# Routing weights of two expert layers spread over the partitions: transfers through memory in place of matmuls and evictions

## The chip, the cores and the metric

The program runs on all 8 cores of one Trainium2 chip, two images of the batch of 16 on each core, with no exchange between cores. The time is that of the slowest core, in microseconds (us) of device time. TensorE (PE) does the matmuls, VectorE (DVE), ScalarE (ACT) and GpSimd (POOL) the elementwise work, SyncE (SP) issues the transfers.

## The reference

A small vision transformer. Tokens h (16 images x 65 tokens x 192) pass a patch embedding, an attention layer, then a block of four pre-norm layers, another attention layer and a last expert layer. In the block of four, layers 1 and 3 add to the dense feed-forward product eight experts, of which each token uses two:

```python
def moe_ffn(x2d, gw, w1, w2):
    logits = x2d @ gw
    vals, idx = jax.lax.top_k(logits, K)
    gsc = jax.nn.softmax(vals, axis=-1)
    cw = jnp.zeros((T, E)).at[jnp.arange(T)[:, None], idx].add(gsc)
    def body(acc, xs):
        w1e, w2e, cwe = xs
        y = gelu(x2d @ w1e) @ w2e
        return (acc + cwe[:, None] * y, None)
    out, _ = jax.lax.scan(body, jnp.zeros_like(x2d), (w1, w2, cw.T))
    return out
```

Here E is 8, K is 2, x2d is T x 192 and the hidden width is 768. cw is the matrix of routing weights: per token and expert the weight with which the expert's output counts, zero for six of the eight.

## The kernel before, in words

**Layout.** Activations lie transposed: features on the 128 partitions, the core's T = 130 tokens along the free dimension. 192 features make one chunk of 128 and one of 64; the hidden width of 768 makes six chunks (FC), three of which (FH) fill a bank of PSUM. All experts are computed for all tokens; the routing weight is multiplied into the hidden activations. As tokens lie on the free dimension, a weight that belongs to a token must be present on all 128 partitions: the tile cwb (128 x 8 x 130) holds it, one row of 130 per expert, the same on each partition.

**Expert layer, TensorE (from line 1614).** `two_up(0)` computes the hidden values of experts 0 and 1 (24 matmuls, with the gates' matmuls among them). Meanwhile DVE and ACT find the best two experts and the softmax of their logits. TensorE transposes the routing weights (line 1681), DVE copies them to cwT (line 1134; experts on the partitions, tokens along the free dimension, repeated every 32 partitions). TensorE computes the dense down product (lines 1685 to 1687, its end counted by f_dn), then spreads: a matmul of a one-row selector `sel` with cwT puts one expert's row of 130 on all 128 partitions (lines 1692 to 1703, six experts), and after `two_up(1)` the last two (lines 1706 to 1708). After that `two_down(0)`, the down products of experts 0 and 1, `two_up(2)`, `two_down(1)`, and so on. `two_down` begins with the low halves (`low`), and waits ahead of each expert's for both of its products.

**The other engines.** ACT evicts the hidden values through Gelu (line 828, two halves per expert) and the spread weights through a copy to cwb (line 818, three evictions: experts 0, 2, 4; 1, 3, 5; 6 and 7). DVE multiplies the first half of each expert's hidden values by cwb (line 1139), POOL the second (line 624), in the order of the experts.

**Weight loads.** SP loads 75 weight matrices in the order of LOADS (lines 73 to 82) into a ring of 20 slots (line 504 on). Load k waits for the last use of load k - 20, in strict order. Around the expert layers the order is:

```python
        for _g in range(E // 2 + 1):
            LOADS += [f"w1_{_l}_{_e}" for _e in range(2 * _g, min(2 * _g + 2, E))]
            LOADS += [f"w2_{_l}_{_e}" for _e in range(2 * _g - 2, 2 * _g) if _e >= 0]
```

While layer 1's experts are computed, SP comes to loads 38 (o2, which waits for the last use of the dense matrix wf1: f_dn), 39 (oc2, waits for the last use of w1_1_0), 40 (wi2, of w1_1_1) and 41 (wf2, of w1_1_2: the end of `two_up(1)`). In layer 3 it comes to 69 (b_o, one transfer, waits for f_dn), 70 (shared, eight transfers), 71 (pair0, three transfers) and 72 (pair1, waits for the last use of w1_3_2). The four transfers of `sel` are issued by SP after load 19, once POOL's memsets are through. The last stage of the kernel uses `sel` too, for another expert layer that the change leaves as it is.

Of the kernel before, what the change touches and what calls it, by code (L numbers as in the profile page):

```python
# [26 lines left out]
T = IMAGES * N  # L27
# [112 lines left out]
def vit_tower(nc, a, out):  # L140
    ctx = ExitStack()
    with ctx:
# [3 lines left out]
        def sem(name):  # L146
            return ctx.enter_context(nc.semaphore(name))

        def count(name, per=1, start=0):
            return Count(sem(name), per, start)  # L150
# [118 lines left out]
        s_sel = sem("s_sel")  # L269
        s_out = sem("s_out")  # L270
        c_mean = sem("c_mean")
        c_sel = sem("c_sel")
        c_mem = sem("c_mem")
        c_eps = sem("c_eps")
        c_cls = sem("c_cls")
# [54 lines left out]
        f_ev0, f_ev1 = count("f_ev0"), count("f_ev1")  # L330
        f_dn = count("f_dn")
        g_log, g_sub, g_exp, g_cw, g_cwt, g_cws = (count(f"g_{x}") for x in ("log", "sub", "exp", "cw", "cwt", "cws"))
        g_bc, g_bev = count("g_bc", 3), count("g_bev", 3)
        e_up, e_act = count("e_up", 2 * E), count("e_act", 2 * E)
        e_muld, e_mulp = count("e_muld", E), count("e_mulp", E)
        e_dn = count("e_dn", E - 1)
# [78 lines left out]
            c = {"q": q_full, "k": k_full, "v": vt_full, "wi": f_up}[name[:-1]]  # L415
            return c.sem, c.at(int(name[-1]), c.per)

        def spread_of(e):

            return e % 2 + 1 if e < 2 * FH else 3  # L420

        def by_chunk(w):

# [18 lines left out]
        NORMED = ((0, 0, NG), (1, 0, NG - 1), (1, NG - 1, NG))  # L442
        R_BANKS = (6, 1, 3)

        block = ctx.enter_context(nc.Block())


        @block.sync
        def _(sp):
# [52 lines left out]
                         src[:, :, D0:D].unsqueeze(2).broadcast_to([128, FC, 2, D1]))]  # L502

            for k, name in enumerate(LOADS):
                if k >= RING:

                    sp.wait_ge(*last_use(k - RING))
                if name == "tok":
                    w = a["weights"][ENTRY["tok"]]
                    sp.dma_start(ring[:, 0, 0:PJ * D // 2], w[:, 0:PJ * D // 2]).then_inc(s_tok, 16)  # L510
                if name == "a_o":
                    sp.wait_ge(c_mean, 3)
                for dst, src in sources(name, ring[:, k % RING, :]):
                    sp.dma_start(dst, src).then_inc(s_w[k % RING], 16)
                if k == 0:
                    sp.dma_start(bw[:, :], a["buckets"]).then_inc(s_bw, 16)
                if k == RING - 1:

                    sp.wait_ge(c_sel, 3)
                    for x in range(HG):  # L520
                        sp.dma_start(sel[x * HP:x * HP + E, :], a["spreads"]).then_inc(s_sel, 16)
            sp.wait_ge(r_res, 1)
# [20 lines left out]
        def _(pool):  # L543
# [5 lines left out]
            pool.iota(iot[:, :, :], [[0, IMAGES], [1, E]], base=0, channel_multiplier=0,  # L549
                      allow_small_or_imprecise_dtypes=True).then_inc(c_mem, 1)  # L550

            pool.memset(cwT[:, :], 0.0).then_inc(c_sel, 1)
            pool.memset(cw_wide[:, :, :], 0.0).then_inc(c_sel, 1)
            pool.memset(sel[:, :], 0.0).then_inc(c_sel, 1)
            pool.wait_ge(s_vec, NVECS)
            for c in range(2):
                pool.tensor_copy(hT[:, c, 0:T:N], vecs("cls", c).broadcast_to([128, IMAGES])).then_inc(c_cls, 1)
# [31 lines left out]
            for layer in range(LAYERS):  # L589
                if layer == 0:  # L590

                    pool.wait_ge(means, 2)
                    pool.memset(PT[:, :, :, :], 0.0)
                if layer:
                    wait(pool, n_u, layer - 1, 4)
                    wait(pool, n_ug, layer, 2)
                else:
                    wait(pool, l_done, 1, 1)
                times_gain("t5_ln2", layer)

                def by_head(u, x, op):

                    h, i = UNITS[u]
                    p = P[:, h, i, :].rearrange("p (h k) -> p h k", h=HB)
                    return pool.tensor_tensor(p, p, x[:, i, h * HB:(h + 1) * HB].unsqueeze(2).broadcast_to([N, HB, N]), op)  # L605

                def subtracted(u):
                    wait(pool, p_max, layer, u + 1)
                    by_head(u, mx, ALU.add).then_inc(p_sub.sem, 1)

                for u in range(4):
                    subtracted(u)
                if layer + 1 < LAYERS:
                    wait(pool, n_u, layer, 2)
                    wait(pool, n_ug, layer, 4)
                    times_gain("t5_ln1", layer + 1)
                if layer in MOE_LAYERS:
                    m = MOE_LAYERS.index(layer)

                    for e in range(E):  # L620
                        wait(pool, g_bev, m, spread_of(e))
                        wait(pool, e_act, m, 2 * e + 2)
                        x = hid[:, slot(e), FH:FC, :]
                        pool.tensor_tensor(x, x, over(cwb[:, e, :], FH), ALU.mult).then_inc(e_mulp.sem, 1)  # L624
# [31 lines left out]
        def _(act):  # L656
# [106 lines left out]
            for layer in range(LAYERS):  # L763
# [40 lines left out]
                else:  # L804
# [3 lines left out]
                    act.activation(gw[:, :, 1:2], gw[:, :, 0:1], ACT.Exp).then_inc(g_exp.sem, 1)  # L808
                    ready(ACT.Gelu)

                    def spread_weights(k):

                        wait(act, g_bc, m, k + 1)
                        if k < 2:
                            dst, x = cwb[:, k:2 * FH:2, :], chunks(bank[:, 6 + k], FH)
                        else:
                            dst, x = cwb[:, 2 * FH:E, :], bank[:, 6:8, 0:T]
                        act.activation(dst, x, ACT.Copy).then_inc(g_bev.sem, 1)

                    for e in range(E):  # L820
                        for s in range(2):
                            wait(act, e_up, m, 2 * e + s + 1)
# [3 lines left out]
                            elif e > 3:  # L826
                                wait(act, e_dn, m, e - 3)
                            act.activation(hid[:, slot(e), s * FH:(s + 1) * FH, :],  # L828
                                           chunks(bank[:, (0, 4)[e % 2] + s], FH), ACT.Gelu).then_inc(e_act.sem, 1)
                        if e != 2 and e < 4:  # L830
                            spread_weights(min(e, 2))
                    ready(ACT.Ln)

            t5_norm(LAYERS, 0)
# [62 lines left out]
        def _(dve):  # L897
# [167 lines left out]
            for layer in range(LAYERS):  # L1065
# [48 lines left out]
                if moe:  # L1114
# [4 lines left out]
                                                       ).then_inc(g_sub.sem, 1))  # L1119

                    wait(dve, g_exp, m, 1)
                    dve.wait_ge(c_sel, 3)
                    dve.tensor_scalar(gw[:, :, 2:3], gw[:, :, 1:2], 1.0, None, ALU.add)
                    for i in range(IMAGES):
                        last = one_hot(i, 1, gw[:, i, 1:2], ALU.mult, m2)
# [7 lines left out]
                    wait(dve, g_cwt, m, 1)  # L1133
                    dve.tensor_copy(cwT[:, :], bank[:, 6, 256:256 + T]).then_inc(g_cws.sem, 1)
                    for e in range(E):
                        wait(dve, g_bev, m, spread_of(e))
                        wait(dve, e_act, m, 2 * e + 1)
                        x = hid[:, slot(e), 0:FH, :]
                        dve.tensor_tensor(x, x, over(cwb[:, e, :], FH), ALU.mult).then_inc(e_muld.sem, 1)  # L1139
# [125 lines left out]
        def _(pe):  # L1265
# [252 lines left out]
            for layer in range(LAYERS):  # L1518
# [166 lines left out]
                dense = blocks(wf, hid[:, DENSE], FC)  # L1685
                chunk1(2, dense, stop=False)
                chunk0(2, dense, stop=False).then_inc(f_dn.sem, 1)
                wait(pe, g_cws, m, 1)
                pe.wait_ge(s_sel, 16 * HG)
                pe.wait_ge(c_sel, 3)  # L1690

                def spread(pair, at):

                    lasts = []
                    for k in range(2):
                        e, r = 2 * pair + k, slice(k * D1, k * D1 + HP)
                        lasts.append(mm(bank[:, 6 + k, at * T:(at + 1) * T], sel[r, e * 128:(e + 1) * 128], cwT[r, :], True, True))
                    return lasts

                for pair in range(FH):  # L1700
                    lasts = spread(pair, pair)
                for last in lasts:
                    last.then_inc(g_bc.sem, 1)
                for g in range(1, E // 2):
                    two_up(g)
                    if g == 1:
                        wait(pe, g_bev, m, 2)
                        spread(FH, 0)[1].then_inc(g_bc.sem, 1)
                    two_down(g - 1)
                two_down(E // 2 - 1)  # L1710

# [184 lines left out]
            last.then_inc(r_cwt, 1)  # L1896
            pe.wait_ge(r_rel, 2)
            chunk1(0, shared, stop=False)
            pe.wait_ge(r_cws, 1)
            for j in range(3):  # L1900
                for q, of in enumerate(HIDDEN):
# [124 lines left out]
```

## Time and profile before

| | |
|---|---|
| median of 3 runs | 261.03 us (261.01 to 261.17) |
| the profiled execution | 260.53 us, span 259.0 us |
| spans of the cores | 257.8 to 259.0 us |
| mean granted clock of TensorE | 0.997 to 1.000 of full speed |
| transfers | 28083 packets, 41.81 MB, 161 GB/s over the span |

The profile is that of the slowest core in one execution. The span runs from the first to the last instruction; the execution's own time is 1.5 us longer, as it also has what lies around the span. A float32 matmul of the program stands as two records, so 24 matmuls show as x48. Matmuls overlap: the start of the next says when TensorE is free, better than the busy time does. "SPq" is SP's queue of transfers: the start and duration of a row are those of the issue, and the landing of the data is told apart.

### The profile page before, as it was taken

Reading aid. Unit: us, or ns where it says so; the run is one execution under the profiler, and the core shown is the slowest. Engines: PE = TensorE matmul, PEld = TensorE weight load, DVE = VectorE, ACT = ScalarE, POOL = GpSimd, SP = SyncE. Lnnn points to the kernel's source line nnn. Section 1 sums busy time; section 2 is a strip of 40 time slices with the busy share of each in tenths; the row PEclk is TensorE's granted clock in tenths of the full one; section 3 lists DMA queues with packets and bytes.
Section 4 is the critical chain, followed back from the end, with each engine's and each line's share of the span. In section 5 each row is a group of like instructions: output and inputs, shape, how many; then the busy total and the mean of one; then the engine's idle time right before and its main releaser. Section 6 shows DMA issues by size and latency. Waiting matters only on the chain.

```text
span 259.0 us, 7680 instructions; the slowest of 8 cores (257.8 to 259.0 us)
## 1 busy us (share of the span) xinstructions
PE 247.6 (96%) x2892; PEld 221.0 (85%) x2892; DVE 110.6 (43%) x280; ACT 103.1 (40%) x264; POOL 57.5 (22%) x80
## 2 busy tenths in 40 slices
PE   7998999999999999999999999999999998999994
PEld 7986988898888999998888988899999985568983
DVE  3436366326635122111752375433123558663451
ACT  2244338332833232222572257235024055675350
POOL 7120233112310333121311131005233450001100
PEclk9999999999999999999999999999999999999999
DMA  6997999999996498898625972524770000000000
GB/s 133 249 240 200 233 298 198 264 372 302 308 343 224 106 248 249 226 257 288 201 77 178 262 222 74 118 68 96 156 232 4 0 4 1 3 0 3 3 4 15
DMA packets 28083, 41.81 MB, mean 161 GB/s; under 512 B 12400, under 2 KB 20208, under 8 KB 28048
## 3 DMA queue, kind: packets, MB, share of 16 engines
q1 hardware_dynamic: 27904, 41.13, 56.5%
q8 instruction: 24, 0.39, 0.6%
q10 hardware_dynamic: 144, 0.20, 0.2%
q14 instruction: 11, 0.09, 0.1%
HBM read 41.22 MB, written 0.10 MB: 160 GB/s over the span
## 4 chain that ended last, share of the span: by engine, by line
PE 85%; ACT 4%; DVE 4%; issue 4%; POOL 1%; DVEq 0%; ACTq 0%; POOLq 0%
PE bank L1267 77%; PE bank L1490 3%; PE bank L1554 2%; PE bank L1774 2%; POOL big L605 1%; DVE big L1035 1%; DVE mx L1042 1%; ACT big L761 1%; ACT big L854 1%; ACT big L890 1%; ACT rstd L663 0%; ACT big L734 0%; DVE xc L1163 0%; ACT rstd L665 0%; ACT kz L721 0%
## 5 line engine op out<-in xcount | busy, mean ns | idle before, releaser
L1267 PE MATMUL bank<-big,ring 128*128 128x130 f32 (+1 forms) x644 | 66.0, 279 | 0.2
L1267 PEld LDWEIGHTS bank<-big,ring 128*128 128x128 f32 (+1 forms) x644 | 59.9, 170 | 4.5 <-issue 2.4
L1267 PE MATMUL bank<-ug,ring 128*128 128x130 f32 (+1 forms) x384 | 39.7, 284 | 0.1
L1267 PEld LDWEIGHTS bank<-ug,ring 128*128 128x128 f32 (+1 forms) x384 | 34.8, 189 | 2.9 <-issue 1.1
L1267 PE MATMUL bank<-xn,ring 128*128 128x130 f32 (+1 forms) x384 | 36.3, 280 | 0.8 <-DVE xn L949 0.8
L1267 PEld LDWEIGHTS bank<-xn,ring 128*128 128x128 f32 (+1 forms) x384 | 33.7, 189 | 2.6 <-issue 1.1
L624 POOL TENSOR_TENSOR big<-big 128x390 f32<-128x390 f32 x16 | 18.1, 1153 | 60.0 <-ACT big L828 30.1
L1139 DVE TENSOR_TENSOR big<-big 128x390 f32<-128x390 f32 x16 | 11.7, 732 | 42.1 <-ACT big L828 33.7
L828 ACT ACTIVATE big<-bank 128x390 f32<-128x390 f32 x32 | 13.5, 502 | 34.0 <-PE bank L1267 34.0
L605 POOL TENSOR_TENSOR big<-big,mx 65x390 f32<-65x390 f32 x16 | 13.4, 835 | 26.2 <-DVE mx L1042 26.2
L586 POOL TENSOR_SCALAR ug_next<-uT,vec 128x130 f32<-128x130 f32 x14 | 8.4, 616 | 43.4 <-DVE ug L1028 40.9
L745 ACT ACTIVATE sq<-uT 128x130 f32<-128x130 f32 x16 | 5.0, 314 | 29.2 <-DVE uT L1018 28.9
L1267 PE MATMUL bank<-big,v 128*64 128x65 f32 (+2 forms) x384 | 15.9, 221 | 0.0
L1267 PEld LDWEIGHTS bank<-big,v 128*64 128x64 f32 (+2 forms) x384 | 14.1, 123 | 1.3
L1267 PE MATMUL bank<-mean_of 128*128 128x128 f32 x68 | 11.7, 331 | 2.3 <-DVE mean_half L907 1.6
L761 ACT ACTIVATE big<-big 65x390 f32<-65x390 f32 x16 | 8.4, 527 | 12.1 <-POOL big L605 11.9
L1267 PEld LDWEIGHTS bank<-mean_of 128*128 128x128 f32 x68 | 10.8, 244 | 2.4 <-issue 2.4
L1080 DVE COPY big<-bank 65x390 f32<-65x390 f32 x16 | 8.9, 557 | 7.3 <-PE bank L1490 7.3
L1267 PE MATMUL bank<-xc,ring 128*128 128x130 f32 (+2 forms) x112 | 11.3, 282 | 0.5 <-DVE xc L1163 0.3
L1035 DVE SCALAR_TENSOR_TENSOR big<-bank,rcol,bias 65x390 f32<-65x390 f32 x16 | 9.8, 615 | 4.1 <-PE bank L1267 4.1
L1267 PE MATMUL bank<-big,ones 128*64 128x195 f32 (+3 forms) x104 | 10.9, 320 | 0.5
L1267 PEld LDWEIGHTS bank<-xc,ring 128*128 128x128 f32 (+2 forms) x112 | 10.0, 181 | 1.5 <-issue 0.9
(214 smaller groups left out, 329.6 us busy)
## 6 DMA issues: line engine op xcount, KB each, us to landing
ring<-in_weights SPq DMA_DIRECT2D x50, 576.0 KB, 7.5
ring<-in_weights SPq DMA_DIRECT2D x19, 384.0 KB, 6.7
ring<-in_weights SPq DMA_DIRECT2D x3, 288.0 KB, 6.7
ring<-in_weights SPq DMA_DIRECT2D x4, 128.0 KB, 5.3
ring<-in_weights SPq DMA_DIRECT2D x1, 480.0 KB, 7.0
ring<-in_weights SPq DMA_DIRECT2D x7, 64.0 KB, 3.9
ring<-in_weights SPq DMA_DIRECT2D x1, 292.0 KB, 2.8
ring<-in_weights SPq DMA_DIRECT2D x6, 48.0 KB, 4.1
```

Of the source, the lines that this page charges most:

```text
L586: pool.tensor_scalar(ug_next[:, c, :], uT[:, c, :], vecs(gain, 2 * layer + c), None, ALU.mult).then_inc(n_next.sem, 1)
L605: return pool.tensor_tensor(p, p, x[:, i, h * HB:(h + 1) * HB].unsqueeze(2).broadcast_to([N, HB, N]), op)
L624: pool.tensor_tensor(x, x, over(cwb[:, e, :], FH), ALU.mult).then_inc(e_mulp.sem, 1)
L761: act.activation(P[:, h, i, :], P[:, h, i, :], ACT.Exp).then_inc(p_exp.sem, 1)
L828: act.activation(hid[:, slot(e), s * FH:(s + 1) * FH, :], chunks(bank[:, (0, 4)[e % 2] + s], FH), ACT.Gelu).then_inc(e_act.sem, 1)
L1035: dve.scalar_tensor_tensor(P[:, h, i, :].rearrange("p (k x) -> p k x", k=2), bank[0:N, 2 * (u % 2):2 * (u % 2) + 2, 0:FH * N], rcol[:, i:i ...
L1080: dve.tensor_copy(PT[0:N, h, i, :], bank[0:N, TBANK[u], 0:HB * N]).then_inc(pt_ev.sem, 1)
L1139: dve.tensor_tensor(x, x, over(cwb[:, e, :], FH), ALU.mult).then_inc(e_muld.sem, 1)
L1267: return pe.matmul(dst, lhs, rhs, start=start, stop=stop)
L1490: last = pe.transpose(bank[0:N, TBANK[u], k * N:(k + 1) * N], P[:, h, i, k * N:(k + 1) * N], ident[0:N, 0:N])
L1554: last = pe.transpose(bank[0:N, VBANK[h][i], j * 128:(j + 1) * 128], cT[:, h * FH + j, i * N:(i + 1) * N], ident)
L1774: last = pe.transpose(bank[0:SCH, transposed_bank(u), k:k + N], bP[:, i, s + x, t * SCH:(t + 1) * SCH], ident[0:N, 0:N])
```

## The change

The routing weights no longer pass TensorE and ACT on their way to cwb. cwT (experts on partitions 0 to 7) is stored to a scratch in memory, rows_out, and two transfers read it back, each to all 128 partitions: experts 0 to 3 and experts 4 to 7. All three are issued by SP at one place of its order of loads: ahead of the load whose index is that of the layer's w1_1 plus 21, that is ahead of load 41 in layer 1 and of load 72 in layer 3. DVE and POOL wait for the transfer that holds their expert. TensorE's wait for `sel` moves to the last stage, and three memsets of POOL count on another semaphore.

```diff
@@ sync
+        SPREADS = {LOAD[f"w1_{layer}_1"] + RING + 1: m for m, layer in enumerate(MOE_LAYERS)}
...
+        rows_out = nc.dram_tensor("rows_out", (len(MOE_LAYERS), E, T), F32, kind="Internal").ap()
...
             for k, name in enumerate(LOADS):
+                if k in SPREADS:
+                    wait(sp, g_cws, SPREADS[k], 1)
+                    sp.dma_start(rows_out[SPREADS[k]], cwT[0:E, :]).then_inc(g_rows.sem, 16)
+                    wait(sp, g_rows, SPREADS[k], 16)
+                    for h in range(2):
+                        e = slice(h * E // 2, (h + 1) * E // 2)
+                        sp.dma_start(cwb[:, e, :], rows_out[SPREADS[k]][e].unsqueeze(0).broadcast_to([128, E // 2, T])).then_inc(g_spread[h].sem, 16)
                 if k >= RING:
                     sp.wait_ge(*last_use(k - RING))
...
-                    sp.wait_ge(c_sel, 3)
+                    sp.wait_ge(c_eps, 6)
@@ gpsimd
-            pool.memset(cwT[:, :], 0.0).then_inc(c_sel, 1)
-            pool.memset(cw_wide[:, :, :], 0.0).then_inc(c_sel, 1)
-            pool.memset(sel[:, :], 0.0).then_inc(c_sel, 1)
+            pool.memset(cwT[:, :], 0.0).then_inc(c_eps, 1)
+            pool.memset(cw_wide[:, :, :], 0.0).then_inc(c_eps, 1)
+            pool.memset(sel[:, :], 0.0).then_inc(c_eps, 1)
...
-                        wait(pool, g_bev, m, spread_of(e))
+                        wait(pool, g_spread[2 * e // E], m, 16)
@@ scalar
-                    def spread_weights(k):
-
-                        wait(act, g_bc, m, k + 1)
-                        if k < 2:
-                            dst, x = cwb[:, k:2 * FH:2, :], chunks(bank[:, 6 + k], FH)
-                        else:
-                            dst, x = cwb[:, 2 * FH:E, :], bank[:, 6:8, 0:T]
-                        act.activation(dst, x, ACT.Copy).then_inc(g_bev.sem, 1)
-
...
-                        if e != 2 and e < 4:
-                            spread_weights(min(e, 2))
@@ vector
-                    dve.wait_ge(c_sel, 3)
+                    dve.wait_ge(c_eps, 6)
...
-                        wait(dve, g_bev, m, spread_of(e))
+                        wait(dve, g_spread[2 * e // E], m, 16)
@@ tensor
-                wait(pe, g_cws, m, 1)
-                pe.wait_ge(s_sel, 16 * HG)
-                pe.wait_ge(c_sel, 3)
-
-                def spread(pair, at):
-
-                    lasts = []
-                    for k in range(2):
-                        e, r = 2 * pair + k, slice(k * D1, k * D1 + HP)
-                        lasts.append(mm(bank[:, 6 + k, at * T:(at + 1) * T], sel[r, e * 128:(e + 1) * 128], cwT[r, :], True, True))
-                    return lasts
-
-                for pair in range(FH):
-                    lasts = spread(pair, pair)
-                for last in lasts:
-                    last.then_inc(g_bc.sem, 1)
                 for g in range(1, E // 2):
                     two_up(g)
-                    if g == 1:
-                        wait(pe, g_bev, m, 2)
-                        spread(FH, 0)[1].then_inc(g_bc.sem, 1)
                     two_down(g - 1)
...
             chunk1(0, shared, stop=False)
+            pe.wait_ge(s_sel, 16 * HG)
             pe.wait_ge(r_cws, 1)
```

## Rows read from the trace of the kernel before

**Rows 1.** The page: busy time and share of each engine; the chain that ended last.
```profile
PE 247.6 (96%) x2892; PEld 221.0 (85%) x2892; DVE 110.6 (43%) x280; ACT 103.1 (40%) x264; POOL 57.5 (22%) x80
...
PE 85%; ACT 4%; DVE 4%; issue 4%; POOL 1%; DVEq 0%; ACTq 0%; POOLq 0%
```

**Rows 2.** Waits: engine line <- releaser: total us, times, longest.
```profile
POOL big L624 <- ACT big L818: 29.9, 2, 19.3
...
SPq L507 <- PE bank L1267: 101.8, 34, 10.0
SPq L522 <- DVE hT L1261: 67.4, 1, 67.4
```

**Rows 3.** Timeline, layer 1: start us, us, engine line op, operands, count [idle before].
```profile
83.33 2.42 PE L1267 MATMUL bank<-big,ring 128*64 128x130 f32 x24
83.50 0.29 DVE L1134 COPY cwT<-bank 128x130 f32<-128x130 f32 x1 [1.21 <-PE bank L1681]
...
85.68 0.94 PE L1267 MATMUL bank<-cwT,sel 32*128 32x130 f32 x12
...
86.55 4.69 PE L1267 MATMUL bank<-xn,ring 128*128 128x130 f32 x48
...
87.41 2.56 POOL L624 TENSOR_TENSOR big<-big 128x390 f32<-128x390 f32 x2 [10.56 <-ACT big L818]
...
91.17 0.49 PE L1267 MATMUL bank<-cwT,sel 32*128 32x130 f32 x4
...
91.59 1.31 PEld L1267 LDWEIGHTS bank<-big,ring 128*64 128x64 f32 x24
```

**Rows 4.** Timeline, layer 3.
```profile
172.25 2.42 PE L1267 MATMUL bank<-big,ring 128*64 128x130 f32 x24
...
174.61 0.94 PE L1267 MATMUL bank<-cwT,sel 32*128 32x130 f32 x12
...
175.47 4.69 PE L1267 MATMUL bank<-xn,ring 128*128 128x130 f32 x48
...
180.10 0.49 PE L1267 MATMUL bank<-cwT,sel 32*128 32x130 f32 x4
...
180.52 1.31 PEld L1267 LDWEIGHTS bank<-big,ring 128*64 128x64 f32 x24
```

**Rows 5.** Timeline of SP's queue, four stretches: single issues of weight loads.
```profile
85.83 0.56 SPq L514 DMA_DIRECT2D ring<-in_weights  x1
...
87.18 1.95 SPq L514 DMA_DIRECT2D ring<-in_weights  x1
...
90.69 0.55 SPq L514 DMA_DIRECT2D ring<-in_weights  x1
...
182.23 0.46 SPq L514 DMA_DIRECT2D ring<-in_weights  x1
```

**Rows 6.** DMAs issued at 77.87, 85.83, 87.18, 163.07, 174.75, 182.23, 255.78 us: KB, us to landing.
```profile
ring<-in_weights SPq DMA_DIRECT2D x1, 576.0 KB, 5.3
...
ring<-in_weights SPq DMA_DIRECT2D x1, 384.0 KB, 4.4
...
ring<-in_weights SPq DMA_DIRECT2D x1, 576.0 KB, 7.1
...
ring<-in_weights SPq DMA_DIRECT2D x1, 292.0 KB, 2.8
...
ring<-in_weights SPq DMA_DIRECT2D x1, 288.0 KB, 3.6
...
ring<-in_weights SPq DMA_DIRECT2D x1, 384.0 KB, 5.6
...
out_T<-hT SPq DMA_DIRECT2D x1, 32.5 KB, 2.2
```

**Rows 7.** Windows, matmuls with mean_of: us, busy (count), clock, DMA share, GB/s.
```profile
1.62:7.03 5.41, 5.41 (x25) 1.00 0.92 177
7.03:8.03 1.00, 1.00 (x11) 1.00 0.69 180
```

More of the change, by code:

```diff
@@ L271, in vit_tower @@
         c_mean = sem("c_mean")
-        c_sel = sem("c_sel")
         c_mem = sem("c_mem")
@@ L332, in vit_tower @@
         g_log, g_sub, g_exp, g_cw, g_cwt, g_cws = (count(f"g_{x}") for x in ("log", "sub", "exp", "cw", "cwt", "cws"))
-        g_bc, g_bev = count("g_bc", 3), count("g_bev", 3)
+        g_spread = [count(f"g_spread{k}", 16) for k in range(2)]
+        g_rows = count("g_rows", 16)
         e_up, e_act = count("e_up", 2 * E), count("e_act", 2 * E)
@@ L416, in last_use @@
             return c.sem, c.at(int(name[-1]), c.per)
-        def spread_of(e):
-            return e % 2 + 1 if e < 2 * FH else 3
+        SPREADS = {LOAD[f"w1_{layer}_1"] + RING + 1: m for m, layer in enumerate(MOE_LAYERS)}
         def by_chunk(w):
```

## The prediction

> **What bounds the kernel now.** First the page's busy shares and the chain that ended last: TensorE is busy for 96% of the span and carries 85% of the chain [rows 1]. So a microsecond of TensorE work that goes is a microsecond won, and one in which TensorE stands still is a microsecond lost, unless something else already holds it. Then the waits: SP, which issues every weight load, waits 101.8 us for TensorE to free slots of the ring and is idle for the last 67.4 us; POOL's products of the expert layers wait for ACT's eviction of the spread weights only twice, once a layer, after having stood idle anyway [rows 2]. The ring therefore runs well ahead of its use, and loads have slack.
>
> Then the timeline around the change, in layer 1 [rows 3] and layer 3 [rows 4]. What the reader is to see there is an order: the dense product runs from 83.33 to 85.68 us; DVE has the transposed routing weights in cwT at 83.50 + 0.29 = 83.8 us; TensorE spreads six experts from 85.68 to 86.55 us, then does the up products of experts 2 and 3, spreads the last two experts from 91.17 to 91.59 us, and goes straight into the down products of experts 0 and 1. The two low halves (24 weight loads) start there, so expert 1's half begins 1.31 / 2 = 0.65 us later, at 92.2 us (181.2 us in layer 3). It needs POOL's second product, done at 87.41 + 2.56 = 90.0 us: 2.2 us to spare.
>
> Last the SP queue, which the change makes carry the weights. Its instructions are in order, and the new transfers stand behind the load of wi2 in layer 1 and behind the load of pair0 in layer 3 (index of the second expert's first matrix, plus 21). Three loads stand just ahead of that place in layer 1, and the first of them overwrites the dense matrix, so it waits until the dense product is through: it is issued at 85.83 us, and the third at 87.18 us, for 1.95 us, so until 89.13 us [rows 5]. In layer 3 it is b_o, shared (eight pieces) and pair0 (three pieces), the last issued from 182.23 to 182.69 us [rows 5].
>
> **What is removed.** Per layer eight matmuls: 86.55 - 85.68 = 0.87 us and 91.59 - 91.17 = 0.42 us of TensorE, 1.29 us, and 2.6 us over both layers [rows 3, 4]. Three evictions of ACT go too (about 0.5 us each, beside TensorE); ACT is not late there, so they are worth nothing. The 2.6 us count only if TensorE doesn't have to wait for the products afterwards. It has to, as shown next, and the new wait is counted from the dense product's end, which lies ahead of the spreads: then the 2.6 us vanish in the wait and are worth nothing either.
>
> **What is added.** On SP, per layer: a wait for cwT, which is long past when SP gets there; a store of 8 rows of 520 bytes; a wait for its landing; two loads of 128 x 2080 bytes, 260 KB each. DVE and POOL now wait for the first load (experts 0 to 3), behind which nothing but the same layer's products stands on either. Moved: three counts of POOL's initial memsets to another semaphore and one wait of TensorE to the last stage, both satisfied long before: nothing.
>
> **Layer 1, step by step.** The store is issued at 89.2 us. The trace has no small store behind loads. Bound from below: a store into an empty queue, as the output's, lands 2.2 us after its issue [rows 6], at 91.4 us. From above: it is drained behind the load ahead of it on the same queue, issued at 87.18 us and landed 7.1 us later, at 94.3 us [rows 5, 6]. I take 94.3: that load, with two others just ahead, took 1.8 us longer than an equal one issued at 77.87 us [rows 6], so loads here are held by those before them, and nothing in the rows lets a store on the same queue pass. The Trainium skill (DMA: Bandwidth & Descriptors, Queues, rings and completion order) has descriptors consumed in ring order on each DMA engine, which says the same. SP goes on at 94.4 us. The first 260 KB: nearest row, 288 KB into an empty queue, 3.6 us; 292 KB took 2.8 us [rows 6]. I take 3.5 us, so 97.9 us. By the Trainium skill (the same page, Anatomy of one DMA), about 2.0 us plus bytes over 436 GB/s, it would be an estimated 2.6 us, which would make the whole sum 1.8 us smaller; the rows are longer and decide. POOL then does its first two products beside DVE's: 2.56 us [rows 3] and 0.1 us to start, ready at 100.6 us. Expert 1's low half starts there instead of at 92.2 us: **+8.4 us**.
>
> **Layer 3.** SP is later here, eleven pieces after b_o. The store is issued at 182.8 us. Below: 185.0 us, as above. Above: the 384 KB piece of pair0 ahead of it landed 5.6 us after 182.23 us, but with pair1 issued right behind; a 384 KB load into a quiet queue took 4.4 us [rows 5, 6]. I take the latter, 186.6 us. Loads from 186.7 us, the first landed at 190.2 us, two products at 192.9 us, against 181.2 us: **+11.7 us**.
>
> **TensorE after the wait.** Its work up to the wait ends 0.87 us earlier than the 91.17 us of before, at 90.3 us, and expert 0's product comes at 97.9 + 1.4 = 99.3 us: 9 us without a matmul in layer 1, and 191.6 - 179.2 = 12 us in layer 3. Nothing of the sort stands in the trace of before except its very start: after 1.62 us of idling, equal matmuls came 25 in 5.41 us, and then 11 in the next 1.00 us [rows 7], of which two or three began before it; that is the spacing of 1.2 GHz and then of 2.4 GHz, though the granted clock reads 1.00 in both windows. So after a long standstill about 5.4 us pass at half speed, a loss of at most 2.7 us; below, nothing. Expert 0's half runs slowly while expert 1's product is still being made, so some of it is hidden: I take 2.0 us a layer, **+4.0 us**. The Trainium skill (TensorE: Matmul & The Clock Gate, Part 1) has idling bring the clock to half and sustained work restore it; this start agrees.
>
> **What is queued behind.** SP's next loads (wf2 at 90.69 us [rows 5], pair1 in layer 3) go out some 5 us later. A slot is used twenty loads after its issue, at 75 loads in 259 us some 60 us on, and SP's own waits show the slack [rows 2]: nothing. If that cover were gone, each would cost what it is late. The second 260 KB lands about 1.2 us after the first and is first needed two rounds of up and down products later, over 12 us: nothing. What is late next, once TensorE resumes, is experts 2 and 3 on POOL (two more of 1.28 us), covered by some 7 us of TensorE work.
>
> **The sum.** 8.4 + 11.7 + 4.0 = 24.1 us. The profiled execution took 260.53 us (span 259.0, 1.5 us around it); the median of the runs, 261.03 us, is 0.5 us above it. 261.0 + 24.1 = 285.1 us; forecast **285 us**, chance 0.5.
>
> **Rivals.**
> (A) The store isn't held by the loads ahead of it, having only eight pieces of 520 bytes. It lands at 91.4 and 185.0 us: 2.9 and 1.6 us less, 280.6 us. For it: the loads before it are mostly small packets that drain unevenly. Against: the loads' landings grow as they queue up [rows 6]. Chance 0.2.
> (B) 128 reads of the same 2 KB, or their cutting into pieces of 520 bytes, are slow: the first spread lands after 5.5 us, as queued loads do, and not 3.5. Twice 2.0 us: 289 us. For it: no load of before has so many reads of one place. Chance 0.17.
> (C) TensorE comes back at full speed: 281.1 us. For it: the granted clock never reads under 1.00; against: the start [rows 7]. Chance 0.08.
> (D) Faster: the transfers are covered. Were SP free at 83.8 us with an empty queue, the store would land at 86.1, the first spread at 89.7 and expert 1's product at 92.4 us, against the 92.2 us of before: even. With loads of 2.8 us it is ahead, and with products ready by 92.2 - 1.29 = 90.9 us it saves the whole 2.6 us: 258.4 us. The point from which it decides: the first spread landed by 92.2 - 2.7 = 89.5 us in layer 1. Against: SP gets there at 89.1 us at the earliest, since the load ahead waits for the dense product [rows 5]. It would need the code's place in the queue to be read wrongly. Chance 0.03; no change at all 0.01.
> The rest, 0.01, is a loss above all of these, from loads that come late.
>
> **Range and chances.** Low end: (A) with spreads of 2.8 us, 280.6 - 1.4 = 279.2, and the clock giving back part of its 4 us: 277. High end: (B) with 2.7 us of clock a layer: 289.1 + 1.4 = 290.5. So 277 to 291 us. A measurement of this kernel can tell about 0.2% (0.5 us) from no change. Slower 0.96, same 0.01, faster 0.03.
>
> **What would show it.** In the trace of after: SP's three new issues near 89.2 and 94.4 us in layer 1, and 12 us more than in before between b_o's issue and the spreads in layer 3; a landing of the store near 5 us in layer 1; a gap of TensorE near 9 us ahead of the down products in layer 1 and near 12 us in layer 3; DVE's and POOL's first products waiting for a DMA and not for ACT; fewer matmuls per microsecond in the first 5 us behind each gap; everything from the input to 85.7 us unchanged, and the stretches between the layers too. Wrong would be: no gap (D), a store that lands within 2.5 us (A), spreads over 5 us (B), full speed behind the gap (C).

## The result, and the profile after

The changed kernel takes 286.20 us (median of 4 runs, 285.68 to 288.84) against 261.10 us for the kernel before beside it: ratio 1.0972, 95% interval 1.0936 to 1.1008, so 9.7% slower. Forecast were 285 us, 277 to 291.

The page of the changed kernel: span and cores, busy shares, the clock in 40 slices, and the chain that ended last.

```profile
span 284.1 us, 7607 instructions; the slowest of 8 cores (279.1 to 284.1 us)
...
PE 249.9 (88%) x2860; PEld 223.7 (79%) x2860; DVE 113.6 (40%) x280; ACT 100.5 (35%) x258; POOL 58.1 (20%) x80
...
PEclk9997999999999559999999999997579999999999
...
PE 76%; DMA 6%; issue 4%; SPq 4%; DVE 4%; ACT 3%; POOL 2%; DVEq 0%; ACTq 0%; POOLq 0%
```

TensorE has lost 8 points of its share [rows 1], not by doing more but by standing still in two places, where the granted clock reads 0.5 to 0.7 (the 7 early in the span, near 25 us, stands in two cores of eight and lies ahead of the expert layers, where the change does nothing yet). The chain, 85% TensorE before, now has 10% of DMA and SP's queue in it. The waits, in the same form as [rows 2]:

```profile
ACT big L825 <- PE bank L1262: 68.3, 8, 22.1
POOL big L630 <- DMA big<-rows_out: 55.7, 2, 32.9
...
DVE big L1134 <- DMA big<-rows_out: 33.0, 2, 17.2
...
PE bank L1262 <- POOL big L630: 23.6, 2, 12.5
...
SPq L137 <- DMA rows_out<-cwT: 6.1, 2, 3.8
```

DVE and POOL now wait for the transfer into cwb, where they waited for ACT's eviction; TensorE, which waited for none of these products before, waits 23.6 us in two pieces for POOL's products. SP waits 6.1 us for its store. Then the timeline of layer 1 (the kernel's slowest core; the dense product starts 0.53 us later than in [rows 3]):

```profile
83.86 2.43 PE L1262 MATMUL bank<-big,ring 128*64 128x130 f32 x24
84.04 0.29 DVE L1129 COPY cwT<-bank 128x130 f32<-128x130 f32 x1 [1.20 <-PE bank L1676]
...
86.13 4.38 PE L1262 MATMUL bank<-xn,ring 128*128 128x130 f32 x48
86.37 3.48 SPq L520 DMA_DIRECT2D ring<-in_weights  x3
...
89.94 0.30 SPq L506 DMA_DIRECT2D rows_out<-cwT  x1
94.11 0.81 SPq L510 DMA_DIRECT2D big<-rows_out  x2
...
100.18 5.00 POOL L630 TENSOR_TENSOR big<-big 128x390 f32<-128x390 f32 x4 [22.79 <-DMA big<-rows_out]
101.60 2.49 PEld L1262 LDWEIGHTS bank<-big,ring 128*64 128x64 f32 x24 [11.29 <-issue]
101.64 6.97 PE L1262 MATMUL bank<-big,ring 128*64 128x130 f32 x48 [11.12 <-POOL big L630]
...
108.44 4.38 PE L1262 MATMUL bank<-xn,ring 128*128 128x130 f32 x48
```

Read it as a relay. cwT is there at 84.3 us. SP is still behind the dense product; its three loads take until 89.8 us. The store is issued at 89.94 us, the loads of the weights 4.2 us later, POOL's products start 6.1 us after that, and TensorE starts on the first low half at 101.64 us, after 11.1 us without work. The two halves' weight loads then take 2.49 us where they took 1.31 us [rows 3]. From the dense product's start to the up products of experts 4 and 5 it is 108.44 - 83.86 = 24.6 us. In the kernel before those up products stand at

```profile
95.87 4.27 PE L1267 MATMUL bank<-xn,ring 128*128 128x130 f32 x46
```

so there it was 95.87 - 83.33 = 12.54 us, and the same, to 0.01 us, on every core and in both layers. In layer 3 of the changed kernel, to be read against [rows 4]:

```profile
184.81 2.42 PE L1262 MATMUL bank<-big,ring 128*64 128x130 f32 x24
...
187.08 4.38 PE L1262 MATMUL bank<-xn,ring 128*128 128x130 f32 x48
...
194.59 0.30 SPq L506 DMA_DIRECT2D rows_out<-cwT  x1
197.28 0.81 SPq L510 DMA_DIRECT2D big<-rows_out  x2
...
202.50 5.01 POOL L630 TENSOR_TENSOR big<-big 128x390 f32<-128x390 f32 x4 [32.93 <-DMA big<-rows_out]
203.93 2.49 PEld L1262 LDWEIGHTS bank<-big,ring 128*64 128x64 f32 x24 [12.66 <-issue]
...
210.80 4.38 PE L1262 MATMUL bank<-xn,ring 128*128 128x130 f32 x48
```

Here the store is issued 9.8 us after the dense product's start, but it holds SP for 2.7 us only; the whole stretch is 210.80 - 184.81 = 26.0 us. The two stretches make 12.0 + 13.5 = 25.5 us on this core, and its span is 25.1 us above that of the slowest core before. So the loss lies in these two stretches; what is left outside them is under 1 us in either direction. The two first loads of the weights, us to landing (compare [rows 6]):

```profile
big<-rows_out SPq DMA_DIRECT2D x1, 260.0 KB, 5.9
...
big<-rows_out SPq DMA_DIRECT2D x1, 260.0 KB, 5.0
```

And TensorE's windows in layer 1, columns as in [rows 7]:

```profile
83.86:90.40 6.54, 6.54 (x74) 1.00 0.34 81
90.40:101.60 11.20, 0.11 (x2) 0.63 0.67 153
101.60:106.90 5.30, 5.26 (x35) 0.50 0.37 90
106.90:112.00 5.10, 5.10 (x53) 0.99 0.63 209
```

While it stands still the granted clock falls to one half (1.2 GHz), and it stays there for the first 5.3 us of the next work.

The time of experiment e3 below is not compared with others, because in all its executions some cores had a mean granted clock of 0.86 to 0.92 where the others had about 0.96; only its landings are used.

### The profile page after: what moved, and what is told of

Read it like the earlier page. It is cut to its first block, busy times and chain, and to the rows that moved or that the text cites. A ratio compares the mean times of both kernels' runs of the same rounds, so it can differ in the third digit from the quotient of the medians.

```text
span 284.1 us, 7607 instructions; the slowest of 8 cores (279.1 to 284.1 us)
## 1 busy us (share of the span) xinstructions
PE 249.9 (88%) x2860; PEld 223.7 (79%) x2860; DVE 113.6 (40%) x280; ACT 100.5 (35%) x258; POOL 58.1 (20%) x80
## 4 chain that ended last, share of the span: by engine, by line
PE 76%; DMA 6%; issue 4%; SPq 4%; DVE 4%; ACT 3%; POOL 2%; DVEq 0%; ACTq 0%; POOLq 0%
PE bank L1262 68%; DMA big<-rows_out 4%; SPq L520 3%; PE bank L1485 3%; DMA rows_out<-cwT 2%; PE bank L1750 2%; PE bank L1549 2%; POOL big L611 1%; POOL big L630 1%; DVE big L1030 1%; DVE mx L1037 1%; ACT big L767 1%; ACT big L885 1%; ACT big L740 0%; ACT big L849 0%
## 5 line engine op out<-in xcount | busy, mean ns | idle before, releaser
L1262 PE MATMUL bank<-big,ring 128*128 128x130 f32 (+1 forms) x644 | 71.7, 297 | 23.8 <-POOL big L630 23.6
L1262 PEld LDWEIGHTS bank<-big,ring 128*128 128x128 f32 (+1 forms) x644 | 65.3, 183 | 28.6 <-issue 26.7
L1134 DVE TENSOR_TENSOR big<-big 128x390 f32<-128x390 f32 x16 | 14.7, 948 | 64.6 <-DMA big<-rows_out 33.0
L1262 PE MATMUL bank<-xn,ring 128*128 128x130 f32 (+1 forms) x384 | 35.7, 279 | 0.8 <-DVE xn L944 0.8
L630 POOL TENSOR_TENSOR big<-big 128x390 f32<-128x390 f32 x16 | 18.7, 1192 | 84.9 <-DMA big<-rows_out 55.7
L767 ACT ACTIVATE big<-big 65x390 f32<-65x390 f32 x16 | 8.4, 526 | 12.2 <-POOL big L611 11.9
L1262 PEld LDWEIGHTS bank<-mean_of 128*128 128x128 f32 x68 | 10.3, 233 | 2.4 <-issue 2.4
L1262 PE MATMUL bank<-big,ones 128*64 128x195 f32 (+3 forms) x104 | 10.9, 320 | 0.5
```

The lines of the kernel that those rows point to most:

```text
L767: act.activation(P[:, h, i, :], P[:, h, i, :], ACT.Exp).then_inc(p_exp.sem, 1)
L1262: return pe.matmul(dst, lhs, rhs, start=start, stop=stop)
```

## The experiments

Where a mean over the cores is given, it is the mean of the differences of two starts, read from the timeline of each of the eight cores in the profiled execution. The ratio is that to runs of the kernel before made beside each experiment, whose medians lay between 261.1 and 261.9 us. "Stretch" is the time from the dense product's start to the up products of experts 4 and 5: 12.54 us before, and on the mean 23.5 us (layer 1) and 25.4 us (layer 3) after. Edits are against the changed kernel.

| | median us | ratio to before | interval |
|---|---|---|---|
| e1, no transfers, other weights | 257.91 | 0.9863 | 0.9845 to 0.9880 |
| e5, transfers that nothing waits for | 257.80 | 0.9882 | 0.9862 to 0.9902 |
| e4, place three loads earlier | 264.97 | 1.0118 | 1.0086 to 1.0149 |
| e8, e4 with a smaller first load | 264.62 | 1.0134 | 1.0112 to 1.0157 |
| e12, e4 with the weight loads held back | 261.70 | 0.9995 | 0.9974 to 1.0015 |
| e9, e4 reading distinct rows | 258.67 | 0.9867 | 0.9850 to 0.9884 |
| e6, issued by POOL | 273.44 | 1.0469 | 1.0444 to 1.0493 |
| e2, e10, TensorE kept warm | 286.18, 284.99 | 1.0933, 1.0876 | 1.0914 to 1.0953, 1.0849 to 1.0904 |
| e7, experts 0 and 1 by TensorE, early | 259.13 | 0.9925 | 0.9904 to 0.9946 |
| e11, the same at the change's place | 270.60 | 1.0328 | 1.0310 to 1.0346 |

**e1: what the removed matmuls are worth.**

```diff
-                if k in SPREADS:
...
-                        wait(pool, g_spread[2 * e // E], m, 16)
+                        wait(pool, n_rs, layer, 2)
...
-                        pool.tensor_tensor(x, x, over(cwb[:, e, :], FH), ALU.mult).then_inc(e_mulp.sem, 1)
+                        pool.tensor_tensor(x, x, over(rstd[:, :], FH), ALU.mult).then_inc(e_mulp.sem, 1)
```

(the same on DVE)

> The changed kernel with its store and its loads of the weights taken out, and the products of the experts multiplied by the norm's rstd (a tile that is there early) in place of the routing weights, so the routing weights are left out of the result. It shows what the removed matmuls and evictions alone are worth. Theory (the loss is all in the wait for the new transfers, and the 8 spreading matmuls a layer are on the path): 261.1 - 2.6 = 258.5 us. Rival (the matmuls lay in the shadow of something else): 261 us.

Measured: 1.4% less, 0.0137 x 261.1 = 3.6 us, more than 2.6. The timeline of layer 1 without them:

```profile
83.98 2.42 PE L1254 MATMUL bank<-big,ring 128*64 128x130 f32 x24
86.24 4.38 PE L1254 MATMUL bank<-xn,ring 128*128 128x130 f32 x48
90.55 4.43 PE L1254 MATMUL bank<-big,ring 128*64 128x130 f32 x48
```

The up products start 86.24 - 83.98 = 2.26 us after the dense product's start, against 86.55 - 83.33 = 3.22 us, and last 4.31 us until the low halves, against 91.59 - 86.55 = 5.04 us [rows 3]: 0.96 + 0.73 = 1.69 us a layer. So 1.69 us and not the 1.29 us that was read. The last pair costs what was read, 0.42 us: from the last up matmul to the first low half it is 0.62 us in the kernel before and 0.20 us here. The rest stands ahead of it. The up products start 0.96 us later behind the first six matmuls, not 0.87, and from their first to their last start they then take 4.42 us in place of 4.11. In e7 below, where one pair stands ahead of them and none behind, they take 4.33 us. So the cost of the first matmuls reaches 0.2 to 0.3 us into the group after them, where the rows that were added up don't show it.

**e5: the traffic without the wait.** The transfers stay, the products use rstd as in e1, and TensorE waits for their landing only ahead of the last stage.

> The changed kernel with all its transfers at their place in SP's order, but the products multiplied by rstd as in e1, so that nothing waits for the transfers until the last stage (the routing weights are left out of the result). It separates the wait from the transfers' own traffic and from the delay of SP's later loads. Theory (all the loss is DVE's, POOL's and so TensorE's wait): as e1, 258 us. Rival (the transfers or the later loads hold other work up): above 261 us.

Measured: 257.80 us, the interval overlaps that of e1. The transfers' traffic, SP's standing still for the store and the later weight loads cost nothing that can be seen. All the loss is the wait, and what the wait does to TensorE's clock.

**e2 and e10: the clock's share.**

```diff
                     two_up(g)
+                    if g == 1:
+                        keep_warm(45, 7)
                     two_down(g - 1)
```

> The changed kernel with 45 float32 matmuls of 128 columns (about 10 us at full speed) on an unused bank of PSUM, ahead of the first down products of each expert layer, where TensorE otherwise stands still for 11 to 12.5 us. Nothing waits for them. Theory (about 2 us a layer are TensorE's clock, which falls while it stands still): no window below full clock in the expert layers, the 24 down products take 4.4 us and not 7, and the time falls from 286.2 to about 281.5 us. Rival (the slow down products are a matter of contention with DVE, POOL and the DMAs, not of the clock): no change, 286 us, or more.

Measured: 286.18 us, so the time that the theory gave was missed, and the rival's 286 us was met, though not for its reason. The down products of layer 1 ran at full speed in every core, but the first product of DVE started 16.1 us after the dense product's start and not 15.4 us (layer 3: 18.1 and not 17.5 us; means over the cores), and in layer 3 the 10.3 us of warming ended long before the weights came. e10 has 46 and 56 of them.

> e2 with 46 warming matmuls in layer 1 and 56 in layer 3, since in e2 the 45 of layer 3 ended 3 to 5 us before the weights came and the clock fell again in most cores. Theory (the clock's share is about 2 us a layer): granted clock 1.00 in both layers, 24 down products in 4.9 us after each wait, 282 to 283 us. Rival (what the clock gives back is taken by transfers that land later while TensorE is busy, as e2's were by 0.7 us a layer): 285 us or more with the down products at full speed.

Measured: 284.99 us, above the 282 to 283 us of the theory and at the rival's edge. Windows of core 2, layers 1 and 3, columns as above:

```profile
90.00:103.00 13.00, 12.57 (x126) 1.00 0.74 166
103.00:108.00 5.00, 5.00 (x50) 1.00 0.61 131
192.00:205.00 13.00, 11.33 (x108) 1.00 0.70 157
205.00:210.00 5.00, 5.00 (x51) 1.00 0.44 116
```

The granted clock is 1.00 throughout. From the first low half to the up products of experts 4 and 5 it now takes 4.7 and 4.6 us on the mean, against 6.6 and 6.4 us in the changed kernel: 1.9 us a layer. Seven of these sixteen stretches (4.3 to 4.4 us) are short also because TensorE was still warming when both products were ready; in the nine others it is 4.85 us, which leaves 1.6 to 1.8 us a layer for the clock. Of the 3.8 us the ratio gives back 1.0972 - 1.0876 = 0.0096, or 2.5 us. The first products again came later, by 0.6 and 0.5 us. Why isn't settled; it may be the scatter between executions.

**e4: the place in SP's queue.**

```diff
-        SPREADS = {LOAD[f"w1_{layer}_1"] + RING + 1: m for m, layer in enumerate(MOE_LAYERS)}
+        SPREADS = {LOAD[f"w1_{layer}_1"] + RING - 2: m for m, layer in enumerate(MOE_LAYERS)}
```

> The changed kernel with the three transfers put three loads earlier in SP's order, ahead of the load that waits for the dense product (load 38, and 69 in layer 3). Theory (place in the queue costs the difference between about 84 and 94 us for the store's landing): the store lands near 86.3 us, 2.3 us after its issue, the first load 5 to 6 us later, at 92 us, expert 1's product at 94.5 us, 2.3 us later than in the kernel before and not 10.5; with less or no fall of the clock, 261.1 + 2 x 2.3 = 265.7 us (264 to 269). Rival (the transfers are slow by themselves wherever they stand): above 275 us.

Measured: 264.97 us, 1.2% above the kernel before in place of 9.7%. The place is 8.5 of the 9.7 points. The timeline of core 1, layer 1:

```profile
84.59 2.43 PE L1262 MATMUL bank<-big,ring 128*64 128x130 f32 x24
...
85.13 0.30 SPq L506 DMA_DIRECT2D rows_out<-cwT  x1
...
86.51 0.81 SPq L510 DMA_DIRECT2D big<-rows_out  x2
...
93.16 5.00 POOL L630 TENSOR_TENSOR big<-big 128x390 f32<-128x390 f32 x4 [15.03 <-DMA big<-rows_out]
...
94.61 7.11 PE L1262 MATMUL bank<-big,ring 128*64 128x130 f32 x48 [3.37 <-POOL big L630]
```

and of core 2:

```profile
84.48 0.81 SPq L510 DMA_DIRECT2D big<-rows_out  x2
...
88.56 5.00 POOL L630 TENSOR_TENSOR big<-big 128x390 f32<-128x390 f32 x4 [12.36 <-DMA big<-rows_out]
...
90.01 0.89 PE L1262 MATMUL bank<-big,ring 128*64 128x130 f32 x12 [0.70 <-POOL big L630]
...
91.26 3.77 PE L1262 MATMUL bank<-big,ring 128*64 128x130 f32 x36 [0.36 <-POOL big L630]
```

The store now holds SP for 1.3 us only (issued at 85.13, the loads at 86.51 us; 1.3 us in every core and both layers). What is left is the landing: core 1's products start 6.6 us after the loads' issue, core 2's 4.0 us. Core 1's TensorE falls to half clock once more (48 records in 7.11 us), core 2's doesn't: its stretch is 12.2 us, 0.35 us shorter than before. Three cores of eight, core 1 among them, fell to half clock, all in layer 1: from the first low half to the next up products they took 6.5 to 7.0 us, and the thirteen stretches at full clock 4.85 us. Here the clock's price, 1.6 to 2.1 us, shows without any warming.

**e9 and e3: one place read 128 times, or 128 places.**

```diff
-                        sp.dma_start(cwb[:, e, :], rows_out[SPREADS[k]][e].unsqueeze(0).broadcast_to([128, E // 2, T])).then_inc(g_spread[h].sem, 16)
+                        sp.dma_start(cwb[:, e, :], a["weights"][ENTRY["q0"]][:, h * 520:(h + 1) * 520].rearrange("p (e t) -> p e t", e=E // 2)).then_inc(g_spread[h].sem, 16)
```

> The changed kernel with the two spreading loads reading 128 different rows of 2080 bytes of a weight matrix in memory instead of the same 2080 bytes 128 times (so the experts are weighted with other numbers). Place, sizes and waits are the same. Theory (reading one place 128 times is slow, 6.0 and 5.2 us to landing against the 3.5 us forecast): the first load lands after 3.0 to 3.8 us, about 2 us less a layer, 282 us. Rival (the slowness comes from the two loads' sizes or from what follows them in the queue): 5 to 6 us to landing again, 286 us.

> e4 with the two loads reading 128 different rows of a weight matrix, as in e3 (other numbers in place of the routing weights). Theory (reading one place 128 times is slow and scatters: 3.9 to 6.7 us from issue to the first product in e4, 2.9 us in every core of e3): 2.9 us in every core and both layers, TensorE's wait under half a microsecond, no fall of its clock, 258.5 to 259.5 us against 265 for e4. Rival (the scatter is from the cores' other traffic): the same scatter as e4, 263 to 265 us.

e3's landings: from the loads' issue to DVE's first product 2.8 to 3.2 us in all cores and both layers, against 3.4 to 6.3 us in the changed kernel at the same place. e9, at e4's place: 2.8 to 3.4 us against 3.7 to 7.0 us, and 258.67 us, 1.3% below the kernel before. The timeline of core 0:

```profile
86.70 0.83 SPq L510 DMA_DIRECT2D big<-in_weights  x2
...
89.62 5.00 POOL L630 TENSOR_TENSOR big<-big 128x390 f32<-128x390 f32 x4 [11.20 <-DMA big<-in_weights]
...
91.47 4.62 PE L1262 MATMUL bank<-big,ring 128*64 128x130 f32 x48
```

POOL starts 2.9 us after the loads' issue, and TensorE goes on in one piece at 91.47 us. The source of the read is thus what separates a loss of 1.2% from a gain of 1.3%. It isn't a matter of pieces of 520 bytes: the packets of both reads are of 2080 bytes in the trace. But the edit changes two things at once. The 128 places lie in a weight tensor, the one place in a scratch that was written just before, and no run reads 128 places of a fresh scratch; so it is not shown that the repetition alone is the cause. The kernel itself can't simply take this form, as it would have to store its weights 128 times.

**e8: half the bytes first.** The cut is at experts 0 and 1 (130 KB) and 2 to 7.

> e4 with the two loads cut at experts 0 and 1 (130 KB) and 2 to 7 (390 KB) in place of 0 to 3 and 4 to 7. Theory (reading one place 128 times costs by the bytes, so half the bytes land earlier): the first load lands some 0.5 to 1 us earlier than in e4 (3.9 us), TensorE waits under 0.5 us for it, the scatter rarely reaches its clock; 261 to 262.5 us. Rival (the landing is latency and scatter, not bytes): as e4, 264 to 265 us.

Measured: 264.62 us, as e4; the first product came 4.7 us (layer 1) and 3.9 us (layer 3) after the loads' issue on the mean, against 5.3 and 4.0 us. Bytes are not the main part of the cost: half of them saved 0.6 us at most, with single cores between 3.1 and 6.2 us. The expectation fell, its rival held.

**e12: no weight load behind.** SP also waits for the first load's landing ahead of its next weight load. The second load of the routing weights is issued before that wait, so one transfer of this core does follow, though the expectation has none.

> e4 with SP waiting for the landing of the first load of the weights before it goes on with the weight matrices, so that no transfer of this core follows until the first half is there. Theory (the scatter of e4 comes from 128 reads of one place, whatever follows): 3.9 to 6.7 us again in layer 1, 264 to 265 us. Rival (the weight matrices issued right behind share the DMA engines and slow it): about 3.9 us in every core, 260.5 to 262 us.

Measured: 261.70 us, level with the kernel before. From the loads' issue to the first product it is 4.0 to 5.3 us in layer 1, where e4 had 3.7 to 7.0 us, and in layer 3 3.7 to 5.0 us, where e4 had 3.8 to 4.3 us. The means hardly moved (5.0 and 4.3 us against 5.3 and 4.0 us). So without weight loads behind it this read still takes 1 to 2 us longer than e9's, which has them behind. What is gone is the longest landings of layer 1, and the time falls with them, by more than the noise. Neither theory held as written: the landings aren't those of e4, and they aren't 3.9 us in every core either. With one profiled execution of each, how much of the long landings the weight loads cause stays open.

**e6: another queue.** POOL waits for cwT, issues the three transfers and goes on to its products; SP's queue is as before the change.

> The changed kernel with the store and the two loads issued by POOL ahead of its products, on its own queue, instead of by SP behind the weight loads. Theory (the loss is the place behind the weight loads): issued at 84 us, the store lands 2 to 3 us later and the first load at 91 to 93 us; TensorE waits 2 to 4 us instead of 11; 264 to 272 us. Rival (the transfers' own latency is the loss, whatever queue carries them): above 276 us.

Measured: 273.44 us, between the theory and its rival. The place in time was as hoped (the store issued 1.1 us after the dense product's start, the loads 2.2 us later), but the loads took 8.4 us (layer 1) and 5.6 us (layer 3) on the mean to the first product. Two things differ from e4, and no run separates them. SP's weight loads went out at the same time on their own queue: while core 2's first load was under way in layer 1, over 1600 packets of theirs were moved too, where e4 had about a hundred (core 1), at its end. And POOL's queue moved the weights in packets of 4160 bytes, SP's in packets of 2080. What is shown is that another queue kept the place in time and still lost 4.7%.

**e7 and e11: the first pair by TensorE.** The weights of experts 0 and 1 go by a pair of matmuls and one eviction; experts 2 to 7 by the transfers, at e4's place (e7) or at that of the change (e11). The first transfer now carries experts 2 and 3, the second 4 to 7. The lines below are TensorE's part.

```diff
+                wait(pe, g_cws, m, 1)
+                pe.wait_ge(s_sel, 16 * HG)
+                for k in range(2):
+                    r = slice(k * D1, k * D1 + HP)
+                    last = mm(bank[:, 6 + k, 0:T], sel[r, k * 128:(k + 1) * 128], cwT[r, :], True, True)
+                last.then_inc(g_cwt.sem, 1)
                 for g in range(1, E // 2):
```

> The weights of experts 0 and 1, which are needed first, are spread by TensorE (two matmuls side by side, one eviction) and those of experts 2 to 7 by the transfers, issued three loads earlier as in e4. Theory (the transfers are late only for the first pair; the six other matmuls are then a pure gain; all eight were worth (261.6 - 257.9) / 2 = 1.8 us a layer): no standstill of TensorE in any core, and 261.6 - 2 x 1.3 = 259 us, faster than the kernel before by 0.8 to 1.1%. Rival (the first loads' scatter, 3.9 to 6.7 us to landing in e4, or the loads' traffic still reaches TensorE): 261 us or more.

Measured: 259.13 us, ratio 0.9925: faster than both kernels, by 0.75% against the kernel before, small but clear of the noise, and just short of the 0.8 to 1.1% expected. Layer 1:

```profile
84.47 2.43 PE L1272 MATMUL bank<-big,ring 128*64 128x130 f32 x24
...
86.83 0.49 PE L1272 MATMUL bank<-cwT,sel 32*128 32x130 f32 x4
...
87.25 4.60 PE L1272 MATMUL bank<-xn,ring 128*128 128x130 f32 x48
...
91.78 4.43 PE L1272 MATMUL bank<-big,ring 128*64 128x130 f32 x48
...
96.05 4.16 PE L1272 MATMUL bank<-xn,ring 128*128 128x130 f32 x44
```

TensorE waits for none of these products in any core. The stretch is 11.58 us in every core and both layers, 0.96 us less than before; the landings scatter as in e4 (3 to 7.4 us) and TensorE doesn't wait for them.

> e7 with the transfers back at the place of the change (behind the three loads). They now carry experts 2 to 7, whose first need is one round of up and down products later, some 8 us. Theory (place decides against a due time): the store is issued 5.5 to 6 us after the dense product's start, the first load's weights are there at 14 to 18 us, and the second pair's products are needed about 15.7 us after it in e7's order; with POOL's 2.6 us for two products TensorE waits 1 to 5 us in layer 1 and 3 to 6 in layer 3, 265 to 270 us. Rival (the cover is enough): 259 us as e7.

Measured: 270.60 us, just above the theory's range; the rival is out. With the same work at the late place the second pair comes too late in some layers: TensorE's longest wait for POOL was 5.7 us on the slowest core.

## Why the prediction was right, and where its terms were off

**The bound, the sign and the mechanism** held: TensorE, late for its products because the new transfers stand in SP's order behind a load that waits for the dense product. e5 shows that the transfers cost nothing unless something waits for them, e4 that the place is most of the loss (8.5 of 9.7 points). The total, 24.1 us forecast, was 10.9 + 12.9 = 23.8 us in the two stretches on the mean over the cores, and 25.5 us on the slowest. That it came so near is partly luck. On the slowest core the first load took 2.4 and 1.5 us more than forecast, the store 1.0 and 1.2 us less, and SP was at its place in layer 3 0.8 us early; the errors mostly cancel.

**The first load of the weights** was the term mis-sized most: 3.5 us forecast from loads whose rows lie apart; 5.9 and 5.0 us on the slowest core, 5.0 and 4.4 us to the first product on the mean. Rival (B), with its 5.5 us, was right in kind and near in size; its 289 us didn't come because the store was shorter. e3 and e9 narrow the cause: as many bytes from 128 places of a weight tensor take about 3 us. Whether the repetition or the freshly written scratch makes the difference is open. The Trainium skill's formula (DMA: Bandwidth & Descriptors, Anatomy of one DMA), which that page fits to transfers issued by GpSimd, gives an estimated 2.6 us. That is close to e9's landings from issue (2.6 to 3.2 us) and well below those of this read (3.2 to 6.8 us in the changed kernel and e4).

**The store behind the loads** was right in layer 1 (5.1 us forecast from issue, 4.2 us on the slowest core, 3.6 to 5.3 us in all) and too high in layer 3 (3.8 us forecast, 2.7 to 3.6 us). With an empty queue it took 1.3 us (e4), less than the 2.2 us that served as its lower bound; so the store can be faster than the output's was, and behind the loads it does wait. Rival (A) didn't hold in layer 1 and held in part in layer 3. SP also reached its place in layer 3 0.8 us earlier than forecast, on the slowest core, as the first issue of the shared weights was short this time (0.44 us against 1.77 us).

**The clock**: 2.0 us a layer forecast, 1.6 to 1.9 us measured (e10), and 1.6 to 2.1 us between cores of e4. Rival (C) is out: the granted clock was 0.50 for 5.3 us of work. The Trainium skill's rule (TensorE: Matmul & The Clock Gate, Part 1), that idling halves the clock and work restores it, is what these windows show.

**What was removed**: 2.6 us forecast, 3.4 us in the trace and 3.6 us by the ratio (e1). What the reading left out is the time that the first six matmuls cost inside the up products after them. The sum didn't hang on it, as it vanished in the wait, as forecast; but rival (D)'s prize was set too low.

**What was costed at nothing** was nothing: the later weight loads, the second load, the moved waits (e5). The figure behind it was loose (twenty loads at 75 in 259 us are 69 us and not 60), without effect.

**Rival (D)**, faster with an early place, asked for the first load by 89.5 us, 6.2 us after the dense product's start. In e4 the layers whose first product started by 5.9 us have a shorter stretch than before, the one at 6.2 us is level, and those at 6.4 us or later have a longer one, so the point was set rightly. What keeps e4 from the gain is the scatter of the landings, as the slowest core sets the time.

## What to carry to other kernels

A transfer can't be earlier than its place in the order of its queue: before moving work from an engine to a DMA, look which waits stand ahead of that place, and not only when its data are ready. Here the data were ready at 84.3 us and the store went out at 89.9 us. The round trip through memory took 5 to 8 us here even with nothing ahead of it in the queue (e4: 1.3 us for the store, 3.7 to 7.0 us for the load), so give it to what is needed late and leave what is needed first on the engine that has it, as e7 does. Where TensorE is the bound and then stands still for long, count the slower clock after it as well (1.6 to 2.1 us a layer here).

## What the runs showed of the hardware that was not expected

Reading one place of 2 KB in a fresh scratch 128 times took 3.7 to 7.0 us to the first use, and 128 places of a weight tensor, in packets of the same size, 2.8 to 3.4 us (e4, e9); halving the bytes hardly helped (e8). A store of 8 rows of 520 bytes was through, with SP's next issue, after 1.3 us. A pair of matmuls on 32 rows, put ahead of the up products, lengthened the stretch by 0.73 us (11.58 us in e7, 10.85 us in e1), while 0.42 us lie between its start and that of the next work; a like pair behind them cost 0.42 us in all (the kernel before against e1).
